# Latent attention: the products over the 192 query rows in five split passes, and a third bank for turned weights

**Trace summary.** The page is one execution under the profiler, slowest core; times in us unless marked ns, Lnnn a source line. Parts: engine busy times, 40 slices in busy tenths (PEclk is TensorE's granted clock), DMA queues, the critical chain, the costliest instruction groups (busy, mean ns, idle before and its releaser), DMA issues. The chain is left out here.

```text
span 1286.2 us, 22336 instructions
## 1 busy us (share of the span) xinstructions
PE 1167.0 (91%) x7132; PEld 969.7 (75%) x7132; DVE 786.0 (61%) x1872; ACT 700.7 (54%) x1519; POOL 355.0 (28%) x353
## 2 busy tenths in 40 slices
PE   5979999999998889998989998879999987998898
PEld 3537787777777789996879998757777766885687
DVE  3757787777877455654435665577777865336521
ACT  3546776777776245553325554448888875323122
POOL 2653332213300310000000001216767735332122
PEclk9999999999999989998999999989999997998799
DMA  4200000000000500000000000010010200000000
GB/s 159 74 22 4 18 21 19 7 20 17 20 3 16 169 33 0 0 1 1 1 25 1 0 0 3 1 49 18 17 34 17 82 2 27 1 1 11 1 1 33
DMA packets 12877, 29.83 MB, mean 23 GB/s; under 512 B 2448, under 2 KB 7872, under 8 KB 12160
## 3 DMA queue, kind: packets, MB, share of 16 engines
q1 hardware_dynamic: 11568, 27.86, 7.1%
q10 hardware_dynamic: 1232, 0.98, 0.3%
HBM read 23.36 MB, written 1.11 MB: 19 GB/s over the span
## 5 line engine op out<-in xcount | busy, mean ns | idle before, releaser
L941 DVE TENSOR_REDUCE a_negmax<-a_ps_s 128x1 f32<-128x128 f32 (+7 forms) x128 | 95.8, 748 | 51.4 <-PE a_ps_s L797 50.2
L888 ACT ACTIVATE a_pt_h<-h_ps_first 128x512 fp32r<-128x512 f32 (+1 forms) x192 | 86.4, 486 | 57.1 <-PE h_ps_first L806 57.1
L966 DVE TENSOR_TENSOR a_pt_l<-h_ps_first,a_pt_h 128x512 fp32r<-128x512 f32 (+1 forms) x192 | 100.5, 550 | 20.0 <-ACT a_pt_h L888 17.3
L2043 ACT ACTIVATE f_w_l<-c_ps_t 128x512 fp32r<-128x512 f32 x144 | 86.1, 598 | 38.6 <-PE c_ps_t L1974 32.4
L876 ACT ACTIVATE g_space<-a_ps_s,a_negmax 128x128 f32<-128x128 f32 (+7 forms) x128 | 95.1, 743 | 15.8 <-DVE a_negmax L941 13.6
L2173 POOL TENSOR_TENSOR f_w2f_l<-g_space,f_w_l 128x512 fp32r<-128x512 f32 x67 | 85.6, 1289 | 58.3 <-ACT g_space L2050 57.9
L66 PE MATMUL m_ps_b<-m_w_h,m_xt_h 128*128 128x352 f32 (+1 forms) x288 | 99.5, 346 | 2.0 <-DVE m_xt_l L1303 2.0
L806 PE MATMUL h_ps_first<-g_ident,g_space 128*128 128x128 f32 x576 | 85.5, 275 | 15.9 <-DVE a_pt_l L966 15.9
L67 PE MATMUL m_ps_b<-m_w_l,m_xt_h 128*128 128x352 f32 (+1 forms) x288 | 94.8, 329 | 0.0
L68 PE MATMUL m_ps_b<-m_w_h,m_xt_l 128*128 128x352 f32 (+1 forms) x288 | 94.5, 328 | 0.0
L1281 ACT ACTIVATE m_silu<-m_ps_b 128x176 f32<-128x176 f32 x144 | 43.9, 316 | 91.6 <-PE m_ps_b L68 90.8
(11 more groups left out here) (377 smaller groups left out, 3535.3 us busy)
## 6 DMA issues: line engine op xcount, KB each, us to landing
a_wh<-wh SPq DMA_DIRECT2D x8, 576.0 KB, 3.7
g_space<-a_rows SPq DMA_DIRECT2D x16, 256.0 KB, 3.8
f_w_h<-c_qq SPq DMA_DIRECT2D x14, 256.0 KB, 3.6
g_space<-w SPq DMA_DIRECT2D x8, 397.0 KB, 5.0
c_qq<-w SPq DMA_DIRECT2D x1, 2048.0 KB, 8.5
mr_w_raw<-w SPq DMA_DIRECT2D x1, 1536.0 KB, 9.3
g_X<-x SPq DMA_DIRECT2D x1, 1024.0 KB, 5.8
g_space<-wb SPq DMA_DIRECT2D x1, 1024.0 KB, 4.7
```

The lines of the kernel that those rows point to most:

```text
L888: act.activation(pt_h[:, lt.row(u) + k0:lt.row(u) + k1, i % 2 * P:(i % 2 + 1) * P], ps_t[:, lt.slot(s, job), 0:(k1 - k0) * P].rearrange("p ...
L941: v.tensor_reduce(negmax[:, i % lt.SLOTS_P:i % lt.SLOTS_P + 1], ps_s[:, i % 2].rearrange("p a c -> p (a c)")[:, 0:(q + 1) * P], AX, ALU.ma ...
L966: v.tensor_tensor(pt_l[at], ps_t[:, lt.slot(s, job), 0:(k1 - k0) * P].rearrange("p (k c) -> p k c", c=P), pt_h[at].bitcast(F32), ALU.subtr ...
L2043: act.activation(p_h[t % nj.SLOTS_P], bank, ACT.Exp).then_inc(high_done, 1)
```

**Old kernel.**

| what | value |
|---|---|
| time, median of 3 (lowest, highest) | 1290.27 us (1281.76, 1293.56) |
| the profiled execution: time, span | 1287.96 us, 1286.2 us |
| its mean granted TensorE clock | 0.968 |
| busy over the span | PE 91%, PEld 75%, DVE 61%, ACT 54%, POOL 28% |
| busy of 100 us, 200 to 300 us (in `latent_heads`) | PE 92.38, DVE 77.51, ACT 72.12 |
| busy of 20 us, 40 to 60 us (in `latent_projections`) | PE 20.00, DVE 15.85, ACT 10.49, POOL 13.06 |

**Reference program.**

```python
q = rmsnorm(hidden_states @ Wq_a, q_norm_w) @ Wq_b        # 256 -> 192 -> 16 heads x (128 + 64)
q_pass, q_rot = (q[..., :D_NOPE], q[..., D_NOPE:])
kv = rmsnorm(hidden_states @ Wkv_a, kv_norm_w) @ Wkv_b    # 256 -> 64 -> 16 heads x (128 + 128)
k_pass, v = (kv[..., :D_NOPE], kv[..., D_NOPE:])
k_rot = (hidden_states @ Wk_rope)[:, :, None, :]
q_rot, k_rot = apply_rope(q_rot, cos, sin), apply_rope(k_rot, cos, sin)
qf = concatenate([q_pass, q_rot]); kf = concatenate([k_pass, k_rot])
scores = einsum('bqhd,bkhd->bhqk', qf, kf) / sqrt(192)
p = softmax(where(tril, scores, min), axis=-1)
o = einsum('bhqk,bkhd->bqhd', p, v).reshape(B, T, H * D_V) @ Wo
```

**Modification.** The fp32 products over the 192 rows become five fp32r passes. The first 128 rows take three (`split3`). Of the last 64 rows the high part lies on partitions 0 to 63 and the low part on 64 to 127, over weights that are doubled, so that one pass gives two terms, and a fifth multiplies by the weights' low part. For this the latents are kept split, the copies of them that GpSimd made are gone, the folded weights are loaded twice for the 64 rows, and each pair's folded query weights are split on ScalarE and VectorE in place of two DMA loads. In `latent_heads` the turned weights have three banks in place of two. The third comes from `ps_u`, where the values of two units now share a bank, so that a unit's values wait until those before it were read. The sums are turned into a free part of a score bank, and the results of a unit are read ahead of the next parts.

```diff
+def latent_queries(pe, g, out, cols):
+
+
+    split3(pe, out, (g.wq_s[:, 0, :], g.wq_s[:, 2, :]), (g.qat_h[:, 0, cols], g.qat_l[:, cols]), True, False)
+    pe.matmul(out, g.wq_s[:, 1, :], g.qat_h[:, 1, cols], start=False, stop=False)
+    return pe.matmul(out, g.wq_s[:, 3, :], g.qat_h[:, 1, cols], start=False, stop=True)
+
+
+def wq_low(v, g, raw, done):
+    v.tensor_tensor(g.wq_s[:, 2, :], raw[:, 0:P], g.wq_s[:, 0, :].bitcast(F32), ALU.subtract).then_inc(done, 1)
+    v.tensor_tensor(g.wq_s[0:QR1, 3, :], raw[0:QR1, P:2 * P], g.wq_s[0:QR1, 1, :].bitcast(F32),
+                    ALU.subtract).then_inc(done, 1)
...
-        qat0 = b.sb("qat0", [P, P])
-        qat1 = b.sb("qat1", [QR1, P])
+        qtail = b.sb("qtail", [P, 2, QR1])
+        wr_h = b.sb("wr_h", [P, 2, H * DR], F32R)
+        wr_l = b.sb("wr_l", [P, 2, H * DR], F32R)
...
                 if not first:
                     sp.wait_ge(w_done, p)
-                sp.dma_start(wh[:], dram["wh"][ds(p, 1)].squeeze(0)).then_inc(wh_loaded, 16)
+                src = dram["wh"][ds(p, 1)].squeeze(0)
+                sp.dma_start(wh[:, :, 0:QL], src[:, :, 0:QL]).then_inc(wh_loaded, 16)
+                sp.dma_start(wh[:, :, QL:WD_N], src[:, :, P:WH_N]).then_inc(wh_loaded, 16)
...
+                    pe.transpose(ps_t[:, 0:P], qa[:], g.ident[:])
+                    pe.transpose(ps_t[:, P:2 * P], qtail[:], g.ident[:])
...
+                        pe.matmul(ps_w[:, c:c + KL], wh[:, head, 0:P], wh[:, head, QD:QD + KL], start=True, stop=True)
+                        pe.matmul(ps_w[:, P + c:P + c + KL], wh[:, head, P:QD], wh[:, head, QD:QD + KL],
                                   start=True, stop=True)
...
-                    pe.wait_ge(lat_evac, 3 * t + 2)
...
+                    rows = slice(t * P, (t + 1) * P)
+                    main_h, tail, main_l = g.qat_h[:, 0, rows], g.qat_h[:, 1, rows], g.qat_l[:, rows]
                     for n in range(2):
-                        pe.matmul(ps_r[:, n, :], qat0[:], g.wr0[:, n * 512:(n + 1) * 512], start=True, stop=False)
-                        mm = pe.matmul(ps_r[:, n, :], qat1[:], g.wr1[:, n * 512:(n + 1) * 512], start=False, stop=True)
+                        cols = slice(n * 512, (n + 1) * 512)
+                        split3(pe, ps_r[:, n, :], (main_h, main_l), (wr_h[:, 0, cols], wr_l[:, 0, cols]), True, False)
+                        pe.matmul(ps_r[:, n, :], tail, wr_h[:, 1, cols], start=False, stop=False)
+                        mm = pe.matmul(ps_r[:, n, :], tail, wr_l[:, 1, cols], start=False, stop=True)
                     mm.then_inc(rope_mm, 1)
...
             pe.wait_ge(g.loaded_ident, 16)
-            staged(4, pe, step)
...
-                    act.activation(qat0[:], ps_t[:, 0:P], ACT.Copy).then_inc(lat_evac, 1)
-                    act.activation(qat1[:], ps_t[0:QR1, P:2 * P], ACT.Copy).then_inc(lat_evac, 1)
+                    act.activation(g.qat_h[:, :, ds(t * P, P)], ps_t[:, 0:2 * P].rearrange("p (a c) -> p a c", a=2),
+                                   ACT.Copy).then_inc(lat_evac, 1)
...
+                    v.wait_ge(wr_hi, 2)
+                    v.scalar_tensor_tensor(wr_l[:, 0, :], g.wr0, g.qnw0[:, 0:1], wr_h[:, 0, :].bitcast(F32),
+                                           ALU.mult, ALU.subtract).then_inc(wr_lo, 1)
+                    v.scalar_tensor_tensor(wr_l[0:QR1, 1, :], g.wr1[0:QR1, :], g.qnw1[0:QR1, 0:1],
+                                           wr_h[0:QR1, 1, :].bitcast(F32), ALU.mult, ALU.subtract).then_inc(wr_lo, 1)
...
+                if three:
+                    t = i - 2
+                    v.wait_ge(lat_evac, 2 * t + 2)
+                    v.tensor_tensor(g.qat_l[:, ds(t * P, P)], ps_t[:, 0:P], g.qat_h[:, 0, ds(t * P, P)].bitcast(F32),
+                                    ALU.subtract).then_inc(lat_lo, 1)
+                    tail = g.qat_h[QR1:P, 1, ds(t * P, P)]
+                    v.tensor_tensor(tail, ps_t[QR1:P, P:2 * P], tail.bitcast(F32), ALU.subtract).then_inc(lat_lo, 1)
+                    v.tensor_tensor(g.kt_l[:, :, ds(t * P, P)], ps_t[:, 2 * P:4 * P].rearrange("p (a c) -> p a c", a=2),
+                                    g.kt_h[:, :, ds(t * P, P)].bitcast(F32), ALU.subtract).then_inc(lat_lo, 1)
+                if two:
+                    t = i - 1
                     v.wait_ge(rrms_done, t + 1)
-                    v.tensor_scalar(qa[:], ps_a[:, 0:QL], rrms[:, 0:1], None, ALU.mult).then_inc(latents_done, 1)
+                    v.tensor_scalar(qa[:], ps_a[:, 0:P], rrms[:, 0:1], None, ALU.mult).then_inc(latents_done, 1)
+                    v.tensor_scalar(qtail[:], ps_a[:, P:QL].rearrange("p (o c) -> p o c", o=1).broadcast_to([P, 2, QR1]),
+                                    rrms[:, 0:1], None, ALU.mult).then_inc(latents_done, 1)
...
-                if three:
-                    t = i - 2
-                    pool.wait_ge(lat_evac, 3 * t + 2)
-                    pool.tensor_copy(g.qat0[:, ds(t * P, P)], qat0[:]).then_inc(qat_kept, 1)
-                    pool.tensor_copy(g.qat1[:, ds(t * P, P)], qat1[:]).then_inc(qat_kept, 1)
...
-    SLOTS_T = 2
+    SLOTS_T = 3
...
+        ps_t2 = b.ps("ps_t2", [P, 512])
+        ps_t = [g.ps_first[:, 0, :], g.ps_first[:, 1, :], ps_t2[:]]
+        ps_u = b.ps("ps_u", [P, 2, 2 * P])
+        ps_sums = ps_s[0:NTL, 0, lt.FREE_BANK, 0:P]
...
+                if i == NT // 2 and not (isinstance(n, int) and n == 0):
+                    pe.wait_ge(slot_free, lt.freed(n - 1, lt.NG))
...
-            def turn(n, s, i, last):
+            def turn(n, i, first):
                 pe.wait_ge(exp_done, NTL * n + i + 1)
                 for j, (k0, k1) in enumerate(lt.GROUPS[i]):
-                    job = lt.group_job[last, i, j]
-                    pe.wait_ge(slot_free, lt.freed(n, job) - lt.SLOTS_T)
+                    job = lt.g_off[i] + j
+                    if not (first and job == 0):
+                        pe.wait_ge(slot_free, lt.slot_wait(n, job))
                     for k in range(k0, k1):
-                        mm = pe.transpose(ps_t[:, lt.slot(s, job), (k - k0) * P:(k - k0 + 1) * P],
+                        mm = pe.transpose(ps_t[lt.slot(job)][:, (k - k0) * P:(k - k0 + 1) * P],
                                           p[:, i % lt.SLOTS_P, k * P:(k + 1) * P], g.ident[:])
                     mm.then_inc(turned, 1)

-            def turn_sums(n, s, last):
-                job = lt.sums_job[last]
-                pe.wait_ge(slot_free, lt.freed(n, job) - lt.SLOTS_T)
-                pe.transpose(ps_t[0:NTL, lt.slot(s, job), 0:P], wsum[:, s, :], g.ident[:]).then_inc(turned, 1)
-
-            def values(n, u, first, last):
+            def turn_sums(s):
+                pe.transpose(ps_sums, wsum[:, s, :], g.ident[:]).then_inc(turned, 1)
+
+            def values(n, u, first):
                 head, q = lt.TILES[2 * u]
                 pe.wait_ge(turned_hi, NG * n + lt.g_off[2 * u + 2])
-                pe.wait_ge(slot_free, lt.tile_freed(n, 2 * u + 1, last))
-                if not (first and u < 2):
-                    pe.wait_ge(u_kept, NU * n + u - 1)
+                pe.wait_ge(slot_free, lt.tile_freed(n, 2 * u + 1))
+                if not (first and u == 0):
+                    pe.wait_ge(u_kept, NU * n + u)
                 if first and u == 0:
                     pe.wait_ge(v_split, 3)
...
             def queries(n, half):
                 if half == 0:
-                    pe.wait_ge(wq_loaded, 32 * n)
-                cols = slice(half * 512, (half + 1) * 512)
-                out = ps_s[:, half, lt.FREE_BANK, :]
-                pe.matmul(out, wq0[:], g.qat0[:, cols], start=True, stop=False)
-                pe.matmul(out, wq1[:], g.qat1[:, cols], start=False, stop=True).then_inc(query_done, 1)
+                    pe.wait_ge(wq_lo, 2 * n)
+                latent_queries(pe, g, ps_s[:, half, lt.FREE_BANK, :],
+                               slice(half * 512, (half + 1) * 512)).then_inc(query_done, 1)
...
+            def weights_high(n):
+                if not (isinstance(n, int) and n == 1):
+                    act.wait_ge(query_done, 2 * n - 2)
+                act.activation(g.wq_s[:, 0:2, :], g.wq[:, ds(n, 1), :].rearrange("p o (a c) -> p (o a) c", a=2),
+                               ACT.Copy).then_inc(q_hi, 1)
+
             def pair(n, s, first, last):
                 for i in range(NTL):
+                    if i == lt.WEIGHTS_AT and not last:
+                        weights_high(n + 1)
...
-                    high_part(n, s, i, first, last)
                     if i % 2 and i > 1:
                         result(n, i // 2 - 1, first)
                     elif i == 1 and not first:
                         result(n - 1, NU - 1, False)
+                    high_part(n, i, first)
...
-            def reciprocals(n, s, first, last):
-                job = lt.sums_job[last]
-                v.wait_ge(turned, lt.count(n, job))
+            def reciprocals(n, first):
```

(94 more changed lines are left out.)

89 lines of the change are left out of this document (34 added, 55 removed).

**Forecast.** TensorE was taken to bound both changed blocks; 10 us from the heads' query products, 15 us from the third bank and 5 us in the projections sum to 30 us, 1290 to 1260 us, range 1245 to 1277 us.

**Effect.** The kernel now needs 3.0% more time.

The changed kernel took 1325.23 us (1324.07 to 1326.88), the kernel before 1286.01 us (the three times of before and one more): the ratio is 1.0299, with a 95% interval of 1.0266 to 1.0333. The profiled execution took 1326.88 us, its span was 1325.1 us.

The account below looks back on a forecast made before the run.

Parts of the forecast that it names:

- The forecast's own way to the other side: Projections chained through VectorE, 2 us on each of eight tiles, heads' waits back at the values: about 1296 us.
- The five passes: Query products: a half goes from two fp32 matmuls, about 1.8 us, to five passes, 1.15 us: 0.65 us less.
- 16 halves in the heads: Heads, with the first pair's halves counted in: the shorter query products save 10 us in all.
- The projections: Rotated part: 10 us saved, but VectorE's extra work, near 0.8 us per tile, leaves 5 us of gain.
- The heads: Heads: 10 us from shorter query products plus 15 us from the third bank.
- extra splits: Heads: VectorE and ScalarE split weights for seven later pairs, one reason to take only 15 us for the third bank.
- The third bank: Heads: it should end most of the 23.7 us of waiting for a free bank of turned weights; 15 us taken.
- a part of the waits will move to the values: Heads: some of the 23.7 us of waiting reappears at the values, one reason to take only 15 us.
- costs nothing: Heads, units' shared bank: a unit's values wait anyway for a later low part than the read; 0 us.
- on the path: Heads: the 10 us saved by shorter query products comes off the kernel's time in full.
- the 16 rotated halves: Projections, rotated part: 16 more halves at 0.65 us less each, another 10 us, of which 5 us was taken.

Follow-up runs that it names:

- the kernel with two banks: Changed kernel with the heads' banks, job counts and reading order as before the change, five-pass queries and weights' split kept: 1308.15 us, ratio 1.0177.

**Why the prediction was wrong.**

The forecast was 1260 us, and the change made the kernel slower, 1325.23 us against 1286.01 us.

**The main cause.** The change put two pieces of work for VectorE in bad places, and TensorE waited behind both, at a clock that fell after the waits. In the projections the low parts of the latents stood behind other work in VectorE's program. In the heads the split of the next pair's weights ran into GpSimd's multiply. With the low parts moved ahead of that work the kernel took 1300.04 us. With the split moved from tiles 2 and 3 to tiles 4 and 5 it took 1307.81 us. With both moved it took 1287.95 us, and the ratio to the kernel before was 1.0003 (0.9986 to 1.0021). Nothing else was changed in these runs. The forecast's own way to the other side was right in kind: it had the projections as a chain through VectorE at 2 us for each of eight tiles, and the waits coming back at the values. It gave that 16 us and a time of about 1296 us, left out the clock and the collision, and put the chance of a kernel slower by over 1% at 0.03.

**The five passes are cheaper, as forecast.** A half of the queries took 1.23 us from its first pass to the next product, against 2.06 us in fp32. The forecast said 0.65 us less, and it was 0.83 us. TensorE's work did get shorter. (The forecast put 16 halves in the heads; two of them lie ahead of the first score, so there are 14, or 11.6 us.) What failed is the step from TensorE's work to the time.

**The projections: 5 us of gain forecast, 21.1 us of loss measured.** The forecast saw that the rotated product would now wait for VectorE's low parts, but took only their own duration, 0.8 us per tile, from the rows. What counts is where they stand in VectorE's program. In one tile the high parts were ready at 57.9 us and the low part of the last rows came at 61.7 us, because a sum of 1.23 us and the mean squares came first. TensorE idled 2.87 us in that tile, 19.2 us in seven waits. The rest of the price was the clock: in the window after the idle time it was 0.50 (1.2 GHz), and the passes started 0.43 us apart and not 0.23. Ten passes at that distance take 4.3 us, where four fp32 products take 4.1 us (two halves of 2.06 us), so in such a tile the five-pass form gave nothing back. With the low parts earlier the wait fell to 5.3 us, the clock from 40 to 80 us rose from 0.79 and 0.74 to 0.98 and 1.00, and the first score came 21.4 us sooner: 13.9 us of waiting, and 7.5 us that, as an estimate by what is left, belong to the clock. The page "TensorE: Matmul & The Clock Gate" of the Trainium skill, section "What's actually happening", has the array's clock gated by how busy it has lately been; the two levels and the fall behind the idle time of this tile agree with it.

**The heads: 25 us of gain forecast, 21.5 us of loss measured.** The forecast counted "extra splits" as short work. Alone they are: 0.28 us each. But in six of seven pairs one of them lay on GpSimd's multiply of 2.37 us, and took 1.9 to 2.5 us. In one of these pairs TensorE then idled 1.77 us, and its clock was at 0.50 for some 3 us after that. Moved by two tiles, the subtractions took 0.28 us in all pairs and the heads fell from 342.3 to 323.4 us, 18.9 us, or about 3 us for each of six pairs hit. Of these, 9.3 us are waits of TensorE for the parts of the turned weights (45.9 us against 36.6). The rest is near what the clock gives: it was 0.96 in five stretches of 43 us and 1.00 with the split moved: 1.7 us in each, 8.6 us in all, as an estimate. The page "SBUF — State Buffer" of the Trainium skill, section "SBUF: two separate sides", says that VectorE and GpSimd share a pair of ports under an exclusive lock, which a VectorE operation with two SBUF inputs needs against a GpSimd operation that reads SBUF, and that the loser blocks fully. The trace agrees: the subtraction has both inputs in SBUF, the multiply too, and the subtraction ended 0.15 us after the multiply. Subtractions with one input in PSUM were not held up: a pair of them over 1024 columns took 1.29 us beside a GpSimd subtraction of 2.38 us, and 1.27 us in a stretch where GpSimd was idle.

**The third bank: 15 us forecast, at most 5 us measured.** The waits for a free bank, 23.7 us before, are not gone with three banks: with both causes removed TensorE waits 17.7 us at the turning and 19.0 us at the values. The waits of before were waits for VectorE's low parts, and a further bank lets TensorE go on only to the next product that needs the same low parts. The forecast named this ("a part of the waits will move to the values") but took it for a small part. Four kernels that share the bank of the values, all with six pairs hit, show what the bank is worth. With the old reading order the heads took 348.3 us with two banks and 348.0 with three; with the early reading they took 347.5 and 342.3. So the third bank gave 5.2 us there, and only together with the early reading; the subtractions that were hit took 1.7 to 2.0 us in the one kernel and 1.9 to 2.5 us in the other, so the collision doesn't explain the gain. With the split out of the way, two banks with the old reading order and no sharing took 1305.62 us and the three banks, the sharing and the new order 1307.81 us: what the bank gave, its companions took.

**The shared bank "costs nothing": not measured alone, and probably wrong.** The runs with only the shared bank or only the early reading (1332.96 and 1329.9 us against 1308.15 us) were hit by the collision in six and five pairs, the run they stand against in three, so their differences mix two things. An estimate: a pair hit cost 3.15 us in the changed kernel (18.9 us for six) and 2.1 us with two banks (6.2 us for three). Six of them, 12 to 19 us, off the 348.3 us of the shared bank leave 329 to 336 us, 11 to 17 us more than the 318.6 us without sharing and without collisions. For the early reading alone the same working gives 10 to 15 us. All the edits of banks and order together cost 4.8 us in the heads by the profiles without collisions (323.4 against 318.6 us), while the intervals of the whole times overlap. No run has one of them alone and no collision.

**Why the mended kernel is no faster.** The forecast had the queries' saving "on the path", and this step failed too. 14 halves at 0.83 us less are 11.6 us in the heads, yet with both moves they took 323.3 us against 320.8 us. TensorE's waits for the parts of the turned weights rose from 24.0 to 36.7 us, which is more than the saving. Nor is it the banks alone: with two banks, the old order and no collision the heads took 318.6 us, 2.2 us less than before the change, and those waits were 33.2 us. So 9.2 of the 11.6 us became waiting. VectorE was busy 244.0 us of the heads before and 242.3 us with both moves, so it has no more work there; the chain of copies and subtractions from turned weights to values, tile by tile, is the likely limit, but no run shortened it, and this is only argued. In the projections the first score comes at 97.4 us against 96.7 us, though the 16 rotated halves there were to give 10 us. VectorE is busy 17.6 us of the 20 from 40 to 60 us, up from 15.85; that it sets the pace there fits, and is argued too.

**What to carry to other kernels.**

Before a shorter product is booked as a gain, look at the engine that feeds it: not how long the new operation takes, but where it stands in that engine's program, what is ahead of it, and what another engine does at the same time. A single number that moves an operation by some microseconds was worth 1.3% here. If two edits each cost 20 us and both together cost the same, suspect a third thing that either of them moves: look in the traces for one operation whose duration differs between the runs. And a bank more for a ring gives little if the thing that frees the bank is also what the next product waits for.

**What the runs showed of the hardware.**

A VectorE subtraction of 128x128 with both inputs in SBUF took 0.28 us alone and 1.57 to 2.50 us when it met a GpSimd multiply of 128x1024; it ended 0.14 to 0.16 us after the multiply. In the kernel with two banks a subtraction of 64x128 that started 0.10 us before the multiply took 2.58 us, and one that started 0.12 us before it took 0.30 us. TensorE's granted clock fell to 0.50 after idle times of 1.77 and 2.87 us. It didn't fall each time: in the same kernel with two banks the wait of 2.17 us before 209.95 us was followed by a clock of 1.00.

```profile
209.95 0.33 PE L836 MATMUL h_ps_first<-g_ident,g_space 128*128 128x128 f32 x1 [2.17 <-DVE a_pt_l L1002]
```

```profile
208.00:209.00 1.00, 0.00 (x0) 0.00 (x0) 1.00 (x1) 0.59 (x3) 1.00 (x1) 1.00 0.00 0
...
210.00:211.00 1.00, 1.00 (x9) 0.97 (x9) 1.00 (x2) 0.28 (x1) 0.00 (x0) 1.00 0.00 0
211.00:212.00 1.00, 1.00 (x7) 0.87 (x7) 1.00 (x3) 0.74 (x1) 0.00 (x0) 1.00 0.00 0
```

The first of these fences is a row of that kernel's timeline, the second its windows. Why the clock held there is open.
